# A graph kernel's one-hot compare reads its iota from SBUF instead of PSUM

## The chip, the cores and the metric

The kernel runs on one core of one Trainium2 chip. Its time is the device time of one execution in microseconds. Each comparison gives the median of several runs; the profile is of one further execution with its own time.

## The reference, cut to what matters

```python
x = layernorm(x + L0(x, src, dst))
x = layernorm(x + L1(x, src, dst, edge_weight))

# L0
agg = segment_sum(h[src], dst, num_segments=12500)
z = relu(((1 + eps) * h + agg) @ W1 + b1) @ W2 + b2
z = (z - mean(z, 0)) * rsqrt(var(z, 0) + 1e-5) * gamma + beta
return z + h

# L1  (edge_row = src, edge_col = dst)
support = segment_sum(edge_val[:, None] * x[edge_col], edge_row, num_segments=12500)
return relu(support @ weight)
```

There are 12500 nodes with 256 features in float32 and 212500 edges, sorted by dst. The first layer sums over dst, the second over src.

## The kernel before, in words

Edges are held as pairs of chunks: a pair is 2 x 128 edges, 831 pairs in all, padded to 26 rounds of 32 pairs. The arrays srcT, dstT and wT hold source, target and weight of edge e in partition e of its chunk.

The first phase sums h[src] over dst, tile by tile (98 tiles of 128 nodes). Four engines share it:

- GpSimd gathers. For each chunk an indirect DMA (gather, L551 to L554) reads 128 rows of x by the indices in idx, which is in SBUF, into the ring, a buffer of 32 pairs. After every 8 pairs it copies the self-loop weights beside the rows (selves_of, L565). Every 4 pairs it waits on s_entered (L580), so that it doesn't overwrite rows that TensorE hasn't read.
- SyncE counts landed rows in groups of 8 pairs (L455 to L458, s_landed) and loads the next indices into idx (L461).
- VectorE makes one-hot matrices (ones_of_tile, L892): for each chunk a 128x128 matrix that is 1 where tile base + iota = dst. One instruction does this for n pairs (equal, L898 to L904), 2n x 128 elements in each partition. With these data a tile has three: the pair it shares with the tile before (256 elements), 8 pairs (2048) and a last pair (256). Before a tile's compares VectorE loads ten numbers of the tile from a table into its registers (entry, L379) and waits on s_acc until TensorE is through with the tile two before.
- TensorE multiplies one-hots by gathered rows and adds them up in PSUM (sum_tile, L1284 and L1294). It waits for the one-hots (s_onehot) and for landed rows (s_landed, once at the tile's start for the first half and once in its middle, L1311, for the rest).

Between these, two tiles at a time (a block), TensorE runs the two layers of L0 on earlier tiles, and VectorE does one step of a sort of the edges by src for the second layer (members, L764; places; take; keyed). This sort compares and multiplies large broadcast operands too; its iota, p_iota, stands in PSUM (L222, filled at L938 from iota_f). The compare of ones_of_tile reads the same p_iota.

The order of work on VectorE is written out by hand (block, L1020): members(k), half of keyed, ones_of_tile(2k+1), the other half, z_stats, places, take, ones_of_tile(2k+2). Behind the last tile's compares stand bucket_regions, run_targets and chunk_rows and then z_stats, on which ScalarE and through it TensorE wait.

The setup turns the lists on TensorE, and ScalarE copies them from PSUM to srcT, dstT and wT (L1591). selfT, the weight of self-loops, comes from srcT - dstT = 0 (L931, L933).

The second phase (L618, L1494, L1155) gathers from the first layer's output, after lists_out has put new lists in the same arrays.

Of the kernel before, what the change touches and what calls it, by code (L numbers as in the profile page):

```python
# [6 lines left out]
P = 128  # L7
# [24 lines left out]
BIG = 1 << 20  # L32
# [22 lines left out]
def gnn(nc, x, src, dst, edge_weight, w1, b1, w2, b2, gamma, beta, eps_gin, w3, lists, stage_dram, z_dram, x1_dram, out):  # L55
# [4 lines left out]
    ds = bass.ds  # L60
# [24 lines left out]
    with ctx:  # L85
        def sb(name, shape, dt):
            return ctx.enter_context(nc.sbuf_tensor(name, shape, dt))
# [43 lines left out]
        current = sb("current", [P, 2, COLS], f32)  # L131
        tile_base = sb("tile_base", [P, NT], f32)
        self_next = sb("self_next", [P, RING, 2], f32)
        ranks_f = sb("ranks_f", [P, THIRDS + 1, NB1], f32)
# [504 lines left out]
        def _(dve):  # L639
# [23 lines left out]
            sync()  # L663
            setup(nc.vector.tensor_scalar(ident[:, :], iota_f[:, 0:P], part_f[:, 0:1], None, ALU.is_equal))
            setup(nc.vector.tensor_scalar(after_bf[:, :], iota_f[:, 0:P], part_f[:, 0:1], None, ALU.is_gt))
            setup(nc.vector.tensor_scalar(run_offset[:, :], part_f[:, :], float(SLOTS), None, ALU.mult))
# [97 lines left out]
            def members(k):  # L764
# [6 lines left out]
                nc.vector.tensor_scalar(local_i[:, :], src_k, BUCKET - 1, None, ALU.bitwise_and).then_inc(s_sort, 1)  # L771
                nc.vector.tensor_scalar(pad[:, :], dst_k, float(BIG), None, ALU.is_ge).then_inc(s_sort, 1)
                after(k, 3)
# [4 lines left out]
                nc.vector.scalar_tensor_tensor(out=p_bucket, in0=pad[:, :], scalar=64.0, in1=bucket_i[:, :], op0=ALU.mult, op1=ALU.add).then_inc(s_sort, 1)  # L778
                nc.vector.scalar_tensor_tensor(out=key[:, :], in0=dst_k, scalar=float(BUCKET),
                                               in1=local_i[:, :], op0=ALU.mult, op1=ALU.add).then_inc(s_sort, 1)  # L780
# [111 lines left out]
            def ones_of_tile(j, bank):  # L892
# [5 lines left out]
                def equal(to, at, n):  # L898
                    at = nc.s_assert_within(at, 0, ROWS - n, skip_runtime_bounds_check_because=IN_RANGE)
                    return nc.vector.scalar_tensor_tensor(  # L900
                        out=to.rearrange("p b c n -> p (b c) n"),
                        in0=p_iota.unsqueeze(1).to_broadcast([P, 2 * n, P]), scalar=base,
                        in1=dstT[:, ds(at, n), :].rearrange("p b c -> p (b c)").unsqueeze(2).to_broadcast([P, 2 * n, P]),
                        op0=ALU.add, op1=ALU.is_equal)  # L904

# [24 lines left out]
            dve.wait_ge(s_lists, TURNS)  # L930
            setup(nc.vector.tensor_tensor(selfT[:, :, :], srcT[:, 0:ROWS, :], dstT[:, :, :], ALU.subtract))  # L931
            sync()
# [299 lines left out]
        def _(pe):  # L1232
# [21 lines left out]
            pe.wait_ge(s_const, 4)  # L1254
            pe.wait_ge(s_setup, 9 + 2 * NB)
            for b in range(NB):
                nc.tensor.matmul(p_counts, ones[:, :], below[:, b, :, :].rearrange("p a t -> p (a t)"), start=(b == 0), stop=(b == NB - 1))
            pe.wait_ge(s_setup, 9 + 2 * NB + 2)
            nc.tensor.matmul(p_unsorted, all_ones[:, :], unsorted_p[:, :], start=True, stop=True).then_inc(s_counted, 1)
# [311 lines left out]
        def _(act):  # L1571
# [14 lines left out]
            for to in (srcT, dstT, wT):  # L1586
                for c in range(2):
                    for b0 in range(0, NB, 4):
                        n = min(4, NB - b0)
                        act.wait_ge(s_turned, n_bank + 1)  # L1590
                        nc.scalar.activation(to[:, b0 * P:(b0 + n) * P, c], ps[:, banks[n_bank % 4], 0:n * P], ACT.Copy).then_inc(s_lists, 1)  # L1591
                        n_bank += 1
# [288 lines left out]
```

## Time and profile before

| what | value |
|---|---|
| median of 3 runs | 4394.51 us (4392.71 to 4395.37) |
| the profiled execution | 4392.71 us |
| its span, first to last instruction | 4389.4 us |
| TensorE's mean granted clock | 0.874 |
| busy: PE / DVE / ACT / POOL | 3459.4 / 2607.0 / 411.8 / 3196.9 us |
| share of POOL, DVE and PE in the span | 73%, 59%, 79% |
| first phase's gathers, first and last start | 7.1 and 2113.5 us |
| second phase's gathers, first and last start | 2327.4 and 4346.0 us |

PE is TensorE, DVE VectorE, ACT ScalarE, POOL GpSimd, SP SyncE. A q behind the name (DVEq, SPq) is the engine's own instruction queue: register loads, DMA issues. Shares of the whole span mix two phases with different work, so most of what follows is read from windows of the first. "issue" as a releaser means that the engine waited for nothing that the profile shows.

### The profile page before, as it was taken

To read this page: it belongs to the slowest core of one execution; us is meant where nothing else is said; L and a number is where in the kernel's file an instruction comes from. 1 tells how busy PE (TensorE), PEld (TensorE's weight loads), DVE (VectorE), ACT (ScalarE), POOL (GpSimd) and SP (SyncE) were. 2 spreads that over 40 slices of the span, in tenths; PEclk is the share of its full clock that TensorE was granted. 3 is DMA by queue.
4 is the path that set the end of the run, shared out by engine and by line. 5 is a ranking of instruction groups with operands and counts; after the bars stand their busy time and mean duration, and the time that the engine had idled before them with its cause. 6 is when DMAs were issued, how large, how long until landed. Compare 5 with 4: busy or idle time off the path is not lost.

```text
span 4389.4 us, 67338 instructions
## 1 busy us (share of the span) xinstructions
PE 3459.4 (79%) x16131; PEld 2903.4 (66%) x16132; DVE 2607.0 (59%) x5746; ACT 411.8 (9%) x1055; POOL 3196.9 (73%) x3460
## 2 busy tenths in 40 slices
PE   2788788787878787887635888888888888888887
PEld 2667676666667676666534767776767677767676
DVE  4888787787878787787474344344344344343443
ACT  0000000000000000000151000000000000000001
POOL 6777777777777777777335777777777777777774
PEclk6888898888888898888857999999999999999998
DMA  5344444444444444444583334434434344443433
GB/s 147 114 120 117 120 118 118 121 115 121 116 121 118 119 118 119 121 116 121 160 293 107 113 115 120 118 116 120 119 116 119 115 120 120 119 115 119 119 116 88
DMA packets 305571, 540.71 MB, mean 123 GB/s; under 512 B 85354, under 2 KB 197854, under 8 KB 305518
## 3 DMA queue, kind: packets, MB, share of 16 engines
q0 software_dynamic: 159616, 435.05, 34.5%
q10 hardware_dynamic: 89348, 67.77, 5.0%
q1 hardware_dynamic: 56554, 37.24, 2.9%
q8 instruction: 26, 0.43, 0.0%
q14 instruction: 27, 0.22, 0.0%
HBM read 490.32 MB, written 46.88 MB: 122 GB/s over the span
## 4 chain that ended last, share of the span: by engine, by line
POOL 32%; issue 27%; DVE 24%; DVEq 6%; PE 5%; DMA 3%; ACT 1%; ACTq 1%; POOLq 0%; SPq 0%; PEldq 0%
POOL ring L618 31%; DVE work L888 5%; DVEq L379 5%; PE ps L1494 3%; DVE slot_is L882 3%; DVE work L785 2%; DVE ps L810 2%; DVE place_f L814 2%; POOL ring L552 1%; DVE ones_sb L900 1%; DMA x_dram<-ring 1%; DVE work L885 1%; PE ps L1284 1%; DMA ring<-x_dram,idx 1%; DVE zstats L927 1%
## 5 line engine op out<-in xcount | busy, mean ns | idle before, releaser
L552 POOL DMA_INDIRECT ring<-in_x,idx x1664 | 1585.3, 953 | 503.2 <-issue 474.5
L618 POOL DMA_INDIRECT ring<-x_dram,idx x1616 | 1527.7, 945 | 522.1 <-issue 489.8
L1494 PE MATMUL ps<-ring,work 128*128 x6448 | 1571.6, 405 | 311.9 <-SPq L528 310.9
L1494 PEld LDWEIGHTS ps<-ring,work 128*128 128x128 f32 x6448 | 1302.0, 204 | 548.0 <-issue 352.6
L1155 DVE TENSOR_SCALAR work<-ps,dstT,wT 128x256 f32<-128x256 f32 x1612 | 741.5, 533 | 1148.9 <-PE ps L1494 1053.4
L1284 PE MATMUL ps<-ring,ones_sb 128*128 x3324 | 899.5, 418 | 132.0 <-DVE ones_sb L900 71.0
L1284 PEld LDWEIGHTS ps<-ring,ones_sb 128*128 128x128 f32 x3324 | 676.2, 210 | 284.8 <-issue 185.1
L900 DVE SCALAR_TENSOR_TENSOR ones_sb<-ps,tile_base,dstT 128x256 f32<-128x256 f32 (+1 forms) x294 | 316.1, 1103 | 218.1 <-issue 204.6
L1367 PEld LDWEIGHTS ps<-work 128*128 128x128 f32 x3384 | 414.6, 191 | 15.0 <-DVE work L888 2.7
L1367 PE MATMUL ps<-work 128*128 128x128 f32 x3384 | 415.8, 274 | 1.9 <-DVE work L888 1.9
L1294 PE MATMUL ps<-ring,ones_sb 128*128 x384 | 153.1, 537 | 230.8 <-DVE ones_sb L900 214.0
L885 DVE TENSOR_TENSOR work<-ps,current 128x768 f32<-128x768 f32 x282 | 266.7, 946 | 0.0
L888 DVE TENSOR_TENSOR work<-slot_is,ps 128x768 f32<-128x768 f32 x282 | 265.6, 942 | 0.0
L1294 PEld LDWEIGHTS ps<-ring,ones_sb 128*128 128x128 f32 x384 | 88.2, 255 | 261.1 <-issue 249.5
L1624 ACT ACTIVATE z_pair<-ps,cols 128x256 f32 (+1 forms) x98 | 41.1, 471 | 1493.8 <-DVE zstats L927 1449.0
L1785 ACT ACTIVATE work<-ps 128x512 f32<-128x512 f32 x49 | 29.3, 597 | 1497.1 <-PE ps L1524 1497.1
L882 DVE TENSOR_TENSOR slot_is<-ps,current 128x384 f32<-128x384 f32 x282 | 154.8, 549 | 6.7
L590 POOL DMA_INDIRECT lists<-work,target x47 | 45.1, 959 | 114.0 <-DMA lists<-work,target 70.9
L810 DVE TENSOR_TENSOR ps<-ps,work 128x588 f32<-128x588 f32 x141 | 109.7, 778 | 21.4 <-DVE place_f L814 0.5
L814 DVE TENSOR_REDUCE place_f<-ps 128x12 f32<-128x588 f32 x141 | 108.7, 771 | 20.6
L1534 PE MATMUL ps<-work 128*128 128x256 f32 x392 | 104.4, 391 | 19.7 <-DVE ones_sb L1186 19.6
L1347 PE MATMUL ps<-hidT,w2s 128*128 128x256 f32 x392 | 113.4, 417 | 3.3 <-ACT hidT L1614 3.3
(244 smaller groups left out, 2109.9 us busy)
## 6 DMA issues: line engine op xcount, KB each, us to landing
ring<-in_x,idx POOLq DMA_INDIRECT x1664
ring<-x_dram,idx POOLq DMA_INDIRECT x1616
z_dram<-z_pair ACTq DMA_DIRECT2D x49, 256.0 KB, 3.1
ones_sb<-x_dram ACTq DMA_DIRECT2D x49, 256.0 KB, 3.8
ring<-z_dram SPq DMA_DIRECT2D x24, 512.0 KB, 6.0
ring<-in_x SPq DMA_DIRECT2D x24, 512.0 KB, 7.5
x_dram<-ring ACTq DMA_DIRECT2D x24, 512.0 KB, 3.6
out<-ones_sb ACTq DMA_DIRECT2D x48, 256.0 KB
```

Of the source, the lines that this page charges most:

```text
L379: _, values = nc.values_load_multi_w_load_instructions(table[0:1, ds(j, 1), :].rearrange("a t f -> a (t f)"), engines=[eng.engine], min_va ...
L552: nc.gpsimd.indirect_dma_start(out=ring[:, q, c, :], out_offset=None, in_=x, in_offset=bass.IndirectOffsetOnAxis(ap=idx[:, q, c:c + 1], ax ...
L618: nc.gpsimd.indirect_dma_start(out=ring[:, q, c, :], out_offset=None, in_=x1_dram, in_offset=bass.IndirectOffsetOnAxis(ap=idx[:, q, c:c + ...
L882: nc.vector.tensor_tensor(slot_is[:, q % 2, :, :], p_iota[:, 0:SLOTS].unsqueeze(1).to_broadcast([P, WIDTH, SLOTS]), current[:, 1, mine].un ...
L885: nc.vector.tensor_tensor(of_run[:, q, :, :], p_iota.unsqueeze(1).to_broadcast([P, WIDTH, P]), current[:, 0, mine].unsqueeze(2).to_broadca ...
L888: nc.vector.tensor_tensor(values[:, q, :, :, :], slot_is[:, q % 2, :, :].unsqueeze(3).to_broadcast([P, WIDTH, SLOTS, 2]), p_packed[:, :, m ...
L900: return nc.vector.scalar_tensor_tensor(out=to.rearrange("p b c n -> p (b c) n"), in0=p_iota.unsqueeze(1).to_broadcast([P, 2 * n, P]), sca ...
L1155: last = nc.vector.tensor_scalar(to[:, b, c, :], bucket_nodes, dstT[:, ds(at + b, 1), c], wT[:, ds(at + b, 1), c], ALU.is_equal, ALU.mult)
L1284: last = nc.tensor.matmul(wide, ones_of[:, b, c, :], summands[:, ds((p + b) & (RING - 1), 1), c, :].rearrange("p a d -> p (a d)"), start=F ...
L1294: nc.tensor.matmul(wide, shared_of[bank][:, 0, c, :], summands[:, ds((new + (RING - 1)) & (RING - 1), 1), c, :].rearrange("p a d -> p (a d)"),
L1367: last = nc.tensor.matmul(p_pack, of_run[:, q, c, :], values[:, q, c, :, :].rearrange("p n f -> p (n f)"), start=(q == 0 and c == 0), stop ...
L1494: last = nc.tensor.matmul(to[:, t * D:(t + 1) * D], ones_of[:, b, c, t * P:(t + 1) * P], ring[:, ds((p + b) & (RING - 1), 1), c, :].rearra ...
```

## The change

The compare gets its operands in the other roles. Before, it forms iota + base and compares with dst. After, dstT holds the negated targets, the compare forms -dst + base and compares with -iota, and -iota is a new array minus_iota in SBUF, made once in the setup. The other edits follow from the sign: ScalarE's copy into dstT gets scale -1, selfT adds instead of subtracting, the sort's test for padding and its key use the negated value, and TensorE's counts of setup instructions rise by one. The second phase's lists are copied as before.

```diff
+        minus_iota = sb("minus_iota", [P, P], f32)
...
+            setup(nc.vector.tensor_scalar(minus_iota[:, :], iota_f[:, 0:P], -1.0, None, ALU.mult))
...
-                nc.vector.tensor_scalar(pad[:, :], dst_k, float(BIG), None, ALU.is_ge).then_inc(s_sort, 1)
+                nc.vector.tensor_scalar(pad[:, :], dst_k, -float(BIG), None, ALU.is_le).then_inc(s_sort, 1)
...
-                nc.vector.scalar_tensor_tensor(out=key[:, :], in0=dst_k, scalar=float(BUCKET),
+                nc.vector.scalar_tensor_tensor(out=key[:, :], in0=dst_k, scalar=-float(BUCKET),
...
                     return nc.vector.scalar_tensor_tensor(
                         out=to.rearrange("p b c n -> p (b c) n"),
-                        in0=p_iota.unsqueeze(1).to_broadcast([P, 2 * n, P]), scalar=base,
-                        in1=dstT[:, ds(at, n), :].rearrange("p b c -> p (b c)").unsqueeze(2).to_broadcast([P, 2 * n, P]),
-                        op0=ALU.add, op1=ALU.is_equal)
+                        in0=dstT[:, ds(at, n), :].rearrange("p b c -> p (b c)").unsqueeze(2).to_broadcast([P, 2 * n, P]),
+                        scalar=base, in1=minus_iota[:, :].unsqueeze(1).to_broadcast([P, 2 * n, P]), op0=ALU.add, op1=ALU.is_equal)
...
-            setup(nc.vector.tensor_tensor(selfT[:, :, :], srcT[:, 0:ROWS, :], dstT[:, :, :], ALU.subtract))
+            setup(nc.vector.tensor_tensor(selfT[:, :, :], srcT[:, 0:ROWS, :], dstT[:, :, :], ALU.add))
...
-            pe.wait_ge(s_setup, 9 + 2 * NB)
+            pe.wait_ge(s_setup, 10 + 2 * NB)
...
-                        nc.scalar.activation(to[:, b0 * P:(b0 + n) * P, c], ps[:, banks[n_bank % 4], 0:n * P], ACT.Copy).then_inc(s_lists, 1)
+                        nc.scalar.activation(to[:, b0 * P:(b0 + n) * P, c], ps[:, banks[n_bank % 4], 0:n * P], ACT.Copy,
+                                             scale=-1.0 if to is dstT else 1.0).then_inc(s_lists, 1)
```

The one place where an instruction is added is VectorE's setup. There stood in a row, before (iota_f is the row 0 to 255, part_f the partition's number, ident the identity):

```order
L662 CAST work<-work 1x99
L664 TENSOR_SCALAR ident<-iota_f,part_f 128x128
L665 TENSOR_SCALAR after_bf<-iota_f,part_f 128x128
L666 TENSOR_SCALAR run_offset<-part_f 128x1
L667 MEMSET ones_bf 128x128
```

and now:

```order
L663 CAST work<-work 1x99
L665 TENSOR_SCALAR ident<-iota_f,part_f 128x128
L666 TENSOR_SCALAR minus_iota<-iota_f 128x128
L667 TENSOR_SCALAR after_bf<-iota_f,part_f 128x128
L668 TENSOR_SCALAR run_offset<-part_f 128x1
```

The new multiply stands behind the identity. Everywhere else the engines' orders differ in line numbers alone (by one or two), and in the operands of the compare. On VectorE, at a tile's compares, it read ps (p_iota), tile_base and dstT:

```order
L900 SCALAR_TENSOR_TENSOR ones_sb<-ps,tile_base,dstT 128x512
L916 UNCONDITIONAL_BRANCH
L900 ISA
L900 SCALAR_TENSOR_TENSOR ones_sb<-ps,tile_base,dstT 128x2048
L900 ISA
L900 SCALAR_TENSOR_TENSOR ones_sb<-ps,tile_base,dstT 128x256
```

and now reads dstT, tile_base and minus_iota, in the same place and number:

```order
L902 SCALAR_TENSOR_TENSOR ones_sb<-dstT,tile_base,minus_iota 128x512
L917 UNCONDITIONAL_BRANCH
L902 ISA
L902 SCALAR_TENSOR_TENSOR ones_sb<-dstT,tile_base,minus_iota 128x2048
L902 ISA
L902 SCALAR_TENSOR_TENSOR ones_sb<-dstT,tile_base,minus_iota 128x256
```

## Rows read from the trace of the kernel before

**Rows 1.** the page, section 5: ... xcount | busy us, mean ns | idle before, releaser.

```profile
L552 POOL DMA_INDIRECT ring<-in_x,idx x1664 | 1585.3, 953 | 503.2 <-issue 474.5
...
L900 DVE SCALAR_TENSOR_TENSOR ones_sb<-ps,tile_base,dstT 128x256 f32<-128x256 f32 (+1 forms) x294 | 316.1, 1103 | 218.1 <-issue 204.6
```

**Rows 2.** the chain of waits in order of time: start us, us, what; first and last block.

```profile
275.27 2.94 DVEq L379
...
2075.61 2.91 DVEq L379
```

**Rows 3.** the list of waits: us in total, times, longest us.

```profile
POOL ring L552 <- issue: 474.5, 1560, 0.3
...
PE ps L1294 <- DVE ones_sb L900: 214.0, 51, 6.0
DVE ones_sb L900 <- issue: 204.6, 97, 3.6
...
PE ps L1284 <- SPq L458: 46.6, 4, 43.6
```

**Rows 4.** the gathers (L552) in one window: us, busy (x), PEclk, DMA, GB/s.

```profile
100.00:2114.00 2014.00, 1519.81 (x1600) 0.87 0.42 118
```

**Rows 5.** the groups of VectorE by shape, columns as in rows 1.

```profile
L900 DVE SCALAR_TENSOR_TENSOR ones_sb<-ps,tile_base,dstT 128x2048 f32<-128x2048 f32 x98 | 230.3, 2350 | 4.9
...
L900 DVE SCALAR_TENSOR_TENSOR ones_sb<-ps,tile_base,dstT 128x256 f32<-128x256 f32 x196 | 93.9, 479 | 213.2 <-issue 204.6 <-PE ps L1267 8.6
...
L845 DVE SCALAR_TENSOR_TENSOR taken<-run_at,part_f,many 128x50 f32<-128x50 f32 x47 | 12.5, 265 | 0.0
```

**Rows 6.** timeline of the setup: start us, us, engine, line, op [idle before].

```profile
44.77 0.95 POOL L552 DMA_INDIRECT ring<-in_x,idx  x1 [0.30 <-issue]
44.95 2.02 DVE L931 TENSOR_TENSOR selfT<-srcT,dstT 128x1792 f32<-128x1792 int32 x1
46.02 1.76 POOL L552 DMA_INDIRECT ring<-in_x,idx  x1 [0.30 <-issue]
47.00 2.03 DVE L933 SCALAR_TENSOR_TENSOR selfT<-selfT,wT 128x1792 f32<-128x1792 f32 x1
...
48.09 1.76 POOL L552 DMA_INDIRECT ring<-in_x,idx  x1 [0.30 <-issue]
```

**Rows 7.** timeline of the setup, VectorE and GpSimd near 22 us.

```profile
21.51 2.02 DVE L682 TENSOR_TENSOR ones_sb<-ones_sb 128x1792 f32<-128x1792 int32 x1 [1.74 <-DMA ones_sb<-in_dst]
21.96 2.39 POOL L552 DMA_INDIRECT ring<-in_x,idx  x1 [0.30 <-issue]
```

**Rows 8.** timeline of one block, near 1015 us.

```profile
1015.14 0.61 DVE L793 TENSOR_TENSOR work<-work 128x882 bf16<-128x882 bf16 x1
...
1015.44 1.13 POOL L552 DMA_INDIRECT ring<-in_x,idx  x1 [0.30 <-issue]
```

**Rows 9.** timeline of the same block, the three compares of one tile.

```profile
1007.31 3.27 DVE L900 SCALAR_TENSOR_TENSOR ones_sb<-ps,tile_base,dstT 128x256 f32<-128x256 f32 x3 [3.37 <-issue]
...
1009.19 0.95 POOL L552 DMA_INDIRECT ring<-in_x,idx  x1 [0.30 <-issue]
```

**Rows 10.** timeline near the end of the first phase.

```profile
2073.33 0.95 POOL L552 DMA_INDIRECT ring<-in_x,idx  x1 [0.30 <-issue]
...
2076.55 0.49 SPq L461 DMA_DIRECT2D idx<-srcT  x1
...
2105.13 1.90 PE L1284 MATMUL ps<-ring,ones_sb 128*128 x8
...
2111.27 0.60 PE L1267 MATMUL ps<-x_pair,self_term 128*128 128x256 f32 x2
...
2113.54 0.95 POOL L552 DMA_INDIRECT ring<-in_x,idx  x1 [0.30 <-issue]
```

**Rows 11.** timeline of TensorE in tile 97.

```profile
2153.75 1.90 PE L1284 MATMUL ps<-ring,ones_sb 128*128 x8
```

**Rows 12.** timeline of the setup, VectorE near 16 us.

```profile
15.93 1.15 DVE L674 CAST work<-ones_sb 128x1792 f32<-128x1792 int32 x1 [4.22 <-DMA ones_sb<-in_dst]
```

More of the change, by code:

```diff
@@ L1254, in _ @@
             pe.wait_ge(s_const, 4)
-            pe.wait_ge(s_setup, 9 + 2 * NB)
+            pe.wait_ge(s_setup, 10 + 2 * NB)
             for b in range(NB):
                 nc.tensor.matmul(p_counts, ones[:, :], below[:, b, :, :].rearrange("p a t -> p (a t)"), start=(b == 0), stop=(b == NB - 1))
-            pe.wait_ge(s_setup, 9 + 2 * NB + 2)
+            pe.wait_ge(s_setup, 10 + 2 * NB + 2)
             nc.tensor.matmul(p_unsorted, all_ones[:, :], unsorted_p[:, :], start=True, stop=True).then_inc(s_counted, 1)
```

## The prediction, made before the changed kernel was run

> **What bounds the kernel now.** I read the page first. The changed compare is L900, 294 instructions with a mean of 1103 ns [rows 1]. All of it belongs to the first phase, the sum over the 98 tiles, which fills a little less than half of the span of 4389.4 us; the second phase reads nothing that the change touches.
>
> Next I asked who paces that phase. The chain of waits has an entry of about 2.8 us for the table load (L379) once per block of two tiles; the first regular one starts at 275.27 us and the last at 2075.61 us, 42 blocks later [rows 2]. That is 42.87 us for a block. In the list of waits, VectorE's 204.6 us before L900 in 97 pieces are no wait for another engine: they are the table load itself, which stands ahead of the compares. TensorE is the one that waits, 214.0 us, for the one-hots of L900 [rows 3]. VectorE sets the pace today.
>
> GpSimd is nearly as tight. Its idle time is 1560 gaps of at most 0.3 us, the fixed gap between two gathers [rows 3]. The window from 100 to 2114 us holds 1600 gathers [rows 4], so 1.259 us each with the small copies among them. A block needs 212500 edges / 128 per gather / 49 blocks = 33.88 gathers, or 42.65 us. That is 99.5% of the 42.87: GpSimd has 0.2 us of room per block, and anything that costs it more makes it the bound. TensorE waits for landed rows (releaser SPq L458) only 46.6 us in four pieces [rows 3], so today the ring of gathered rows is ahead of the use.
>
> **What the change does to one instruction.** The order on every engine is the same but for one added multiply in the setup. What differs is where the compare reads: before, the iota comes from PSUM (p_iota) and dstT from SBUF; after, both tensors come from SBUF (dstT and minus_iota). The lengths stay: 256, 2048 and 256 elements for a tile.
>
> Its own duration first. L900 takes 2350 ns with 2048 elements and 479 with 256 [rows 5], so 1792 elements take 1871 ns and 0.21 us is fixed. With both tensors in SBUF, L933 takes 2.03 us for 1792 elements (and L931 2.02) [rows 6], so 0.16 us is fixed there. The 0.05 us between them can be the base that L900 reads as a pointer, or the PSUM read. L845, all in SBUF with a pointer, takes 265 ns for 50 elements [rows 5], 0.21 us fixed, though it also writes out a sum. I take 0 change, with bounds of minus 0.05 us and nothing.
>
> Now its neighbour. Three places in the setup have a long VectorE instruction with two SBUF inputs beside the gathers. L931 runs from 44.95 to 46.97 us; the gather that starts at 46.02 takes 1.76 us instead of 0.95. L933 runs from 47.00 to 49.03; the gather at 48.09 takes 1.76 us [rows 6]. L682 runs from 21.51 to 23.53; the gather at 21.96 takes 2.39 us [rows 7]. One rule fits all three: the gather needs something 0.13 us after its start (0.13 is fitted to the first) and gets it when the VectorE instruction ends. 46.97 - 46.15 = 0.82 us, measured 0.81. 49.03 - 48.22 = 0.81, measured 0.81. 23.53 - 22.09 = 1.44, measured 1.44. A short one in the middle of the phase fits too: L793 ends at 1015.75, the gather of 1015.44 takes 1.13 us, 0.18 more than usual [rows 8]. The gap between gathers doesn't swallow the delay: from 46.02 to 48.09 is 2.07 us = 1.25 + 0.82. And the opposite case: L900, with one input in PSUM, runs from 1007.31 to 1010.58 us, and the gather of 1009.19 inside it takes 0.95 us [rows 9]. So a second SBUF input is what stops a gather, and the change gives it to the longest VectorE instruction of the phase.
>
> One inference of the Trainium skill speaks against this: SBUF — State Buffer, section "Who interferes with whom", says that descriptor generation needs the write interface of the port pair that VectorE and GpSimd share, while a two-input tensor operation takes only its read interface, and reports a probe in which tensor_tensor did not stall a DMA. By that the sum would be 0 (rival A); the rows above disagree, with 0.81, 0.81 and 1.44 us.
>
> **The price of one tile.** The 2.35 us compare is longer than the 1.25 us from gather to gather, so every one catches a gather. If the gathers' needs fall evenly, the first one in the window comes 0 to 1.25 us after its beginning, and the delay is 2.35 less that: 1.10 to 2.35 us, mean 1.73. A 256-element compare (0.48 us) can hold a gather too. The one in front only shifts the need that the long one catches next: in total 1.62 - r if the need falls r into the first 0.52 us, 2.87 - r otherwise, again 1.73 in the mean. The one behind starts just before the long one ends (three compares of 0.48, 2.35 and 0.48 us fill 3.27 us [rows 9]), and I take it that the held gather goes first; if not, it adds 0.39 us a tile.
>
> **The sum.** By blocks: 42.65 + 2 x 1.73 = 46.1 us for GpSimd against 42.87 for VectorE, so GpSimd becomes the bound, and the other two get 3.2 us of waiting per block. Over the phase:
> - The phase hangs on tile 95: the one-hots of tile 97 wait for its end (s_acc), and behind them stands VectorE's work on regions and targets, which the other engines wait for. Tiles 0 to 95 hold about 816 pairs, so the 1632nd gather is the last they need. It starts at 2073.33 us, and its group has landed by the index load that SyncE issues at 2076.55 [rows 10]. 96 tiles' delays lie ahead of it: 96 x 1.73 = 166 us. The first two fall while the ring fills for the first time; they count, since TensorE waits for that fill.
> - Absorbed: what TensorE has left of tile 95 behind its last wait for landed rows runs from 2105.13 to 2111.87 us, 6.7 us [rows 10]. The tile could end at 2076.55 + 6.7 = 2083.3 and ends at 2111.9. This lead of 28.6 us is used up before anyone waits.
> - 166 - 28.6 = 137 us later.
> - Tile 97 needs the 1664th gather, which starts at 2113.54 us; with 98 x 1.73 = 169 us and 3.2 us to land it is there at 2286, and TensorE comes to that half of the tile at 2153.75 + 137 = 2291 [rows 10, 11]. Nothing is added, with 5 us of room.
>
> The other edits: ScalarE's copies of dstT with scale -1, and the changed signs and operations, are the same instructions with another constant, 0. The added multiply of 128x128 lies between L845's 265 ns and the 479 ns of 256 elements [rows 5]; it stands behind the identity that TensorE's first transposes wait for, and ahead of 4.22 us in which VectorE idles for the load of dst [rows 12], so it costs nothing; uncovered it would be those 0.3 to 0.5 us. TensorE's count goes from 9 to 10 with it, without effect.
>
> The profiled execution took 4392.7 us, its span 4389.4; the median of the runs is 4394.5, 1.8 more. 4392.7 + 137 + 1.8: **4531 us**, 3.1% slower.
>
> **Bounds.** If the rhythm of the blocks locks the phases, the delay is anywhere in 1.10 to 2.35 us a tile: 4472 to 4592 us. A lock over all tiles is unlikely, for a block's 33.88 gathers are no whole number; from 1.45 to 2.0 us it is 4505 to 4558.
>
> **Rivals.**
> - A: no gather is held. For: no row shows a compare that rereads one row of minus_iota with both inputs in SBUF; L933 reads plain rows. Against: rows 6 and 7. Time: 4394 us, no change.
> - B, on the other side: no gather is held, and the 0.05 us was the PSUM read. Three compares a tile, 98 tiles: 15 us off VectorE's path; GpSimd's 42.65 us a block and the lead of 28.6 us leave room for it. It decides if both conditions hold: 4380 us, faster. Against: rows 6, and L845's 0.21 us.
> - C: the held gather is let in only after the short compare behind the long one. For: it is queued directly behind, starting before the long one ends. Against: no row; no such pair is in the trace. 96 x 0.39 = 37 us more: 4568 us.
> - D: whichever comes first keeps the other out for its whole length, the gather the compare too. Then a compare starts at a gather's end, and the next gather's need comes 0.43 us later (1.25 + 0.13 - 0.95): 2.35 - 0.43 = 1.92 us a tile, 96 x 1.92 - 28.6 = 156, so 4551 us. Against: L931 starts 0.18 us into the gather of 44.77 and takes the usual 2.02 us [rows 6]. The Trainium skill (SBUF — State Buffer, "Who interferes with whom") says that whoever issues first gets the shared pair for the whole instruction; this row shows a gather that kept nothing from VectorE 0.18 us after its start.
>
> **How the numbers follow.** Forecast 76%, C 8%, D 6%, A 6%, B 4%. A difference under 0.2% (9 us) can't be told from none here. The range leaves out A, B and the ends of a phase lock: below, the forecast with 1.33 us a tile (4493); above, C with 10 us of the same (4578). Slower 0.90, same 0.06, faster 0.04.
>
> **What the profile after would show.** The compare of 2048 elements still at about 2350 ns. The gathers of the first phase with a mean of about 1055 ns instead of 953 (169 us / 1664): one of 2.0 to 3.3 us beside each long compare, the others at 946. A block of 46 us instead of 42.87. TensorE waiting for landed rows (SPq L459) in place of one-hots, and VectorE waiting for TensorE's tile ahead of L902. The second phase as long as now. The prediction is wrong if the gathers stay at 946 beside the compare (A, B), if VectorE's compares grow by more than 0.1 us (D), if the blocks stay at 42.9 although gathers are long, or if their excess is well off 1.73 us a tile.

## The result, and the profile after

The changed kernel takes 4500.7 us (median of 4 runs, 4498.1 to 4507.7) against 4394.7 us: a ratio of 1.0245, 95% interval 1.0227 to 1.0263. That is slower by 106 us, inside the forecast range of 4493 to 4578 and 30 us short of the forecast 4531. The profiled execution took 4496.8 us, its span is 4494.7 us, the mean granted clock of TensorE 0.875 (before 0.874).

The kernel before has 4394.7 us here and 4394.5 above, because one more of its runs counts. From the page after: engines on the chain that ended last, and the costliest groups (line, engine, operation, out<-in, count | busy us, mean ns | idle time before them, what ended most of it).

```profile
POOL 60%; issue 22%; PE 8%; DVE 5%; DMA 3%; DVEq 1%; ACT 1%; POOLq 1%; ACTq 0%; SPq 0%; PEldq 0%
...
L553 POOL DMA_INDIRECT ring<-in_x,idx x1664 | 1714.9, 1031 | 502.8 <-issue 473.2
L619 POOL DMA_INDIRECT ring<-x_dram,idx x1616 | 1527.6, 945 | 517.9 <-issue 488.2
...
L1285 PE MATMUL ps<-ring,ones_sb 128*128 x3324 | 936.2, 431 | 393.7 <-SPq L459 358.5
```

In the page before, the line of the chain was:

```profile
POOL 32%; issue 27%; DVE 24%; DVEq 6%; PE 5%; DMA 3%; ACT 1%; ACTq 1%; POOLq 0%; SPq 0%; PEldq 0%
```

VectorE's share (DVE and DVEq) fell from 30% to 6%, and GpSimd's rose from 32% to 60%. The gathers of the first phase (L553) went from 953 to 1031 ns beside [rows 1], 129.6 us in all; those of the second phase (L619) stay at 945 ns. The changed compare, by shape:

```profile
L902 DVE SCALAR_TENSOR_TENSOR ones_sb<-dstT,tile_base,minus_iota 128x2048 f32<-128x2048 f32 x98 | 231.8, 2365 | 4.4
...
L902 DVE SCALAR_TENSOR_TENSOR ones_sb<-dstT,tile_base,minus_iota 128x256 f32<-128x256 f32 x196 | 94.7, 483 | 221.4 <-issue 188.8 <-PE ps L1268 32.6
```

It cost 2350 and 479 ns [rows 5]: the compare itself has hardly changed, and its neighbour on GpSimd pays. The list of waits (us in total, times, longest):

```profile
POOL ring L553 <- issue: 473.2, 1556, 0.3
...
PE ps L1285 <- SPq L459: 358.5, 66, 47.1
...
DVE ones_sb L902 <- issue: 188.8, 94, 3.5
DVE runs_i L821 <- ACT ranks_f L1674: 153.7, 43, 38.0
...
DVE ones_sb L902 <- PE ps L1268: 32.6, 4, 17.1
PE ps L1295 <- DVE ones_sb L902: 27.9, 8, 5.6
```

TensorE waited 214.0 us for one-hots and 46.6 for landed rows [rows 3]; now it is 27.9 and 358.5. Between 100 us and the end of the phase GpSimd has its fixed gaps of 0.3 us and, as before, next to nothing else (12.0 us of waiting for TensorE in all, 10.8 before). It has become the bound.

From here on, a gather's need is the moment 0.13 us behind its recorded start, and its position is its distance from the start of the long compare: a need at +0.21 comes 0.21 us after that start. A gather is held by what it takes over 0.95 us.

Now three tiles of the block loop, an odd, an even and an odd one, with the long compare and the gathers that meet it (timeline of after: start us, us, engine, line, operation [idle before]):

```profile
779.23 2.35 DVE L902 SCALAR_TENSOR_TENSOR ones_sb<-dstT,tile_base,minus_iota 128x2048 f32<-128x2048 f32 x1
779.33 3.08 POOL L553 DMA_INDIRECT ring<-in_x,idx  x1 [0.30 <-issue]
...
898.30 2.40 DVE L902 SCALAR_TENSOR_TENSOR ones_sb<-dstT,tile_base,minus_iota 128x2048 f32<-128x2048 f32 x1
898.38 0.95 POOL L553 DMA_INDIRECT ring<-in_x,idx  x1 [0.30 <-issue]
899.63 1.89 POOL L553 DMA_INDIRECT ring<-in_x,idx  x1 [0.30 <-issue]
...
915.70 1.19 POOL L553 DMA_INDIRECT ring<-in_x,idx  x1 [0.31 <-issue]
916.12 2.35 DVE L902 SCALAR_TENSOR_TENSOR ones_sb<-dstT,tile_base,minus_iota 128x2048 f32<-128x2048 f32 x1
917.19 2.10 POOL L553 DMA_INDIRECT ring<-in_x,idx  x1 [0.30 <-issue]
```

The same place of an even tile in the kernel before, where the first input is in PSUM:

```profile
836.38 2.35 DVE L900 SCALAR_TENSOR_TENSOR ones_sb<-ps,tile_base,dstT 128x2048 f32<-128x2048 f32 x1
836.47 0.95 POOL L552 DMA_INDIRECT ring<-in_x,idx  x1 [0.30 <-issue]
837.73 0.95 POOL L552 DMA_INDIRECT ring<-in_x,idx  x1 [0.30 <-issue]
```

The two gathers stand where those of 898.38 and 899.63 stand in the kernel after; the second one is not held here.

In each of the held gathers, the end of the long compare plus 0.82 us (0.95 - 0.13) is the gather's end: 779.23 + 2.35 + 0.82 = 782.40, measured 782.41; 898.30 + 2.40 + 0.82 = 901.52, measured 901.52; 916.12 + 2.35 + 0.82 = 919.29, measured 919.29. The rule of [rows 6, 7] holds as it was set down, with one thing those rows could not show. The gather that starts 0.10 us into the compare is held for 2.13 us (3.08 - 0.95). The one that starts 0.08 us into it isn't held at all, and the compare takes 2.40 instead of 2.35. So the window in which a gather is held doesn't open with the compare's recorded start, but about 0.22 us behind it (a need at +0.21 passes, one at +0.23 is held). The traces of all eight kernels of this document whose long compare reads SBUF twice, uncut, bear it out: 173 needs between +0.06 and +0.21 pass, and all 756 between +0.24 and +2.20 are held to the compare's end within 0.06 us. (Up to +0.04 the short compare in front can hold one.)

The phase ends as follows, in the timeline near the last gather that tile 95 needs, the 1632nd:

```profile
2199.68 1.94 POOL L553 DMA_INDIRECT ring<-in_x,idx  x1 [0.30 <-issue]
...
2203.74 0.49 SPq L462 DMA_DIRECT2D idx<-srcT  x1
...
2204.19 3.56 PE L1285 MATMUL ps<-ring,ones_sb 128*128 x8 [4.94 <-SPq L459]
...
2217.41 0.60 PE L1268 MATMUL ps<-x_pair,self_term 128*128 128x256 f32 x2
2218.25 3.27 DVE L902 SCALAR_TENSOR_TENSOR ones_sb<-dstT,tile_base,minus_iota 128x256 f32<-128x256 f32 x3 [17.05 <-PE ps L1268]
```

Beside [rows 10], that gather starts 126.4 us later (2199.68 - 2073.33), and tile 95 ends 106.1 us later (2218.0 against 2111.9). The gathers of the second phase, from the view of their line, in after and then in before (count: min/median/max ns, first and last start us; forms):

```profile
L619 POOL DMA_INDIRECT ring<-x_dram,idx x1616: 942/946/962, 2433.5 to 4452.0; - x180
```

```profile
L618 POOL DMA_INDIRECT ring<-x_dram,idx x1616: 942/946/962, 2327.4 to 4346.0; - x180
```

The first starts 106.1 us later and the last 106.0. The whole loss stands at the end of tile 95, and nothing is added or given back behind it.

### The profile page after: what moved, and what is told of

Its sections match the earlier page's. It is cut to its first block, busy times and chain, and to the rows that moved or that the text cites. A ratio compares the mean times of both kernels' runs of the same rounds, so it can differ in the third digit from the quotient of the medians.

```text
span 4494.7 us, 67339 instructions
## 1 busy us (share of the span) xinstructions
PE 3470.9 (77%) x16131; PEld 2917.1 (65%) x16132; DVE 2621.8 (58%) x5747; ACT 413.3 (9%) x1055; POOL 3326.1 (74%) x3460
## 4 chain that ended last, share of the span: by engine, by line
POOL 60%; issue 22%; PE 8%; DVE 5%; DMA 3%; DVEq 1%; ACT 1%; POOLq 1%; ACTq 0%; SPq 0%; PEldq 0%
POOL ring L619 30%; POOL ring L553 29%; PE ps L1495 3%; PE ps L1285 2%; DMA x_dram<-ring 1%; DMA ring<-x_dram,idx 1%; PE ps L1368 1%; DVE work L890 1%; DVEq L380 1%; DMA z_dram<-z_pair 1%; DMA ring<-in_x,idx 1%; DVE work L887 0%; ACT ring L1726 0%; POOL ring L566 0%; DVE slot_is L884 0%
## 5 line engine op out<-in xcount | busy, mean ns | idle before, releaser
L553 POOL DMA_INDIRECT ring<-in_x,idx x1664 | 1714.9, 1031 | 502.8 <-issue 473.2
L619 POOL DMA_INDIRECT ring<-x_dram,idx x1616 | 1527.6, 945 | 517.9 <-issue 488.2
L1285 PE MATMUL ps<-ring,ones_sb 128*128 x3324 | 936.2, 431 | 393.7 <-SPq L459 358.5
L902 DVE SCALAR_TENSOR_TENSOR ones_sb<-dstT,tile_base,minus_iota 128x256 f32<-128x256 f32 (+1 forms) x294 | 318.4, 1110 | 225.8 <-issue 188.8
L1368 PEld LDWEIGHTS ps<-work 128*128 128x128 f32 x3384 | 430.8, 198 | 17.7 <-DVE work L890 2.8
L1368 PE MATMUL ps<-work 128*128 128x128 f32 x3384 | 428.9, 280 | 2.0 <-DVE work L890 2.0
L1452 PE MATMUL ps<-ident,ones_sb 128*128 128x128 f32 x196 | 48.0, 427 | 85.4 <-DVE ones_sb L1079 68.4
```

The lines of the kernel that those rows point to most:

```text
L553: nc.gpsimd.indirect_dma_start(out=ring[:, q, c, :], out_offset=None, in_=x, in_offset=bass.IndirectOffsetOnAxis(ap=idx[:, q, c:c + 1], ax ...
L619: nc.gpsimd.indirect_dma_start(out=ring[:, q, c, :], out_offset=None, in_=x1_dram, in_offset=bass.IndirectOffsetOnAxis(ap=idx[:, q, c:c + ...
L902: return nc.vector.scalar_tensor_tensor(out=to.rearrange("p b c n -> p (b c) n"), in0=dstT[:, ds(at, n), :].rearrange("p b c -> p (b c)"). ...
L1285: last = nc.tensor.matmul(wide, ones_of[:, b, c, :], summands[:, ds((p + b) & (RING - 1), 1), c, :].rearrange("p a d -> p (a d)"), start=F ...
L1368: last = nc.tensor.matmul(p_pack, of_run[:, q, c, :], values[:, q, c, :, :].rearrange("p n f -> p (n f)"), start=(q == 0 and c == 0), stop ...
```

## The experiments

Below, "held time per tile" is worked out from all gathers of the trace that meet a tile's three compares: what they take over 945 ns, divided by 98. Before it is 0.01 us, after 1.33. "Excess" is the same over all 1664 gathers: 12.9 us before, 142.4 after. The part of it away from the compares is 12 to 14 us in most kernels.

### Is it the second SBUF input?

The changed kernel with -iota in PSUM and all else as changed (the second phase's lists get their sign back):

```diff
-                        scalar=base, in1=minus_iota[:, :].unsqueeze(1).to_broadcast([P, 2 * n, P]), op0=ALU.add, op1=ALU.is_equal)
+                        scalar=base, in1=p_iota.unsqueeze(1).to_broadcast([P, 2 * n, P]), op0=ALU.add, op1=ALU.is_equal)
...
-            setup(nc.vector.tensor_copy(p_iota, iota_f[:, 0:P]))
+            setup(nc.vector.tensor_copy(p_iota, minus_iota[:, :]))
```

> The changed kernel with one thing taken back: the negated iota stands in PSUM (p_iota is filled with it, and the sort's current is negated to match), so the compare has one input in SBUF and one in PSUM again. Roles, signs and the scale -1 stay. Theory (a second SBUF input holds the gathers): the gathers beside the long compare are back at 946 ns, their mean at about 953 ns, and the time is that of before, 4395 us within 10. Rival (the swapped roles or the signs cost the time): it stays at about 4500 us.

Measured: 4394.3 us, ratio 0.9998 [0.9987, 1.0008]; excess 13.6 us.

The opposite, the kernel before with nothing but its iota read from SBUF:

```diff
-                        in0=p_iota.unsqueeze(1).to_broadcast([P, 2 * n, P]), scalar=base,
+                        in0=iota_f[:, 0:P].unsqueeze(1).to_broadcast([P, 2 * n, P]), scalar=base,
```

> The kernel before with one thing changed: the compare reads iota_f in SBUF as its first input in place of p_iota in PSUM; dstT stays positive and the second input, nothing is negated. Theory: 4500 us within 15, gathers' mean about 1030 ns, each long compare holding one gather by about 1.3 us. Rival (it matters which of the two comes second, the one-row iota or dst): the gathers are held less or more than in the changed kernel, and the time is off 4500 by over 20 us.

Measured: 4501.2 us, ratio 1.0242 [1.0222, 1.0262]; excess 142.7 us, 1.34 us a tile. Where the iota lies is the whole of the change: signs, roles, ScalarE's scale and the added multiply cost nothing that can be told. The gathers' group of each kernel's page shows it, first with -iota in PSUM, then with iota in SBUF:

```profile
L553 POOL DMA_INDIRECT ring<-in_x,idx x1664 | 1586.1, 953 | 502.8 <-issue 471.5
```

```profile
L552 POOL DMA_INDIRECT ring<-in_x,idx x1664 | 1715.2, 1031 | 504.3 <-issue 472.1
```

### Which compare holds them?

The kernel before, with iota from SBUF for the long compare alone, and then for the short ones alone:

```diff
+                        in0=(iota_f[:, 0:P] if n == BATCH else p_iota).unsqueeze(1).to_broadcast([P, 2 * n, P]), scalar=base,
```

```diff
+                        in0=(p_iota if n == BATCH else iota_f[:, 0:P]).unsqueeze(1).to_broadcast([P, 2 * n, P]), scalar=base,
```

> The kernel before; only the long compare (2048 elements) reads iota_f in SBUF, the two of 256 elements keep p_iota in PSUM. Theory: nearly the whole loss, for the long one catches a gather every time: 4490 to 4510 us. If the short compares carry a part of their own (a hold of up to 0.3 us each, or a hold that lasts through the one behind the long one), the time is 10 to 30 us under that of the run with all three.

> The kernel before; only the two short compares (256 elements) read iota_f in SBUF, the long one keeps p_iota in PSUM. Theory: a window of 0.48 us less about 0.2 at its start catches one gather in four, by 0.14 us in the mean: 98 x 2 x 0.03 = 6 us of gathers' time, of which the lead takes all, so 4395 us within 8. Rival (any two-input compare costs the gathers about the same): 4440 us or more.

Measured: long alone 4502.7 us, ratio 1.0244 [1.0224, 1.0264], excess 138.4 us, 1.28 us a tile; short alone 4395.8 us, ratio 1.0002 [0.9992, 1.0012], excess 18.0 us, 0.04 us a tile. The long compare does it. With the short ones alone the 1632nd gather starts at 2080.7 us, 7.4 later than before, and the run isn't longer: the lead swallows it.

### When is the held gather let in?

The changed kernel with the long compare as two of 1024 elements, one queued behind the other:

```diff
-                equal(heads_of[bank], head, BATCH)
+                for part in range(0, BATCH, BATCH // 2):
+                    equal(heads_of[bank][:, part:part + BATCH // 2], head + part, BATCH // 2)
```

> The changed kernel with the long compare cut into two of 1024 elements each, both with two SBUF inputs. They last about 1.28 us each and follow each other without a gap. Theory (a held gather goes as soon as the instruction that holds it ends, even with the next one queued): a gather let in between the halves has its successor's need 1.25 us later, about where the second half ends, so a tile costs the gathers 0.4 to 0.8 us instead of 1.33, and the time is 4410 to 4445 us. Rival C of the prediction (the hold lasts on through an instruction that is queued directly behind): 1.3 to 1.5 us a tile as before, 4500 us or more.

Measured: 4421.5 us, ratio 1.0054 [1.0035, 1.0074]; excess 53.4 us, 0.41 us a tile, a block of 43.43 us. The timeline of one tile, first half of the long compare and the gather in it:

```profile
734.16 1.28 DVE L902 SCALAR_TENSOR_TENSOR ones_sb<-dstT,tile_base,minus_iota 128x1024 f32<-128x1024 f32 x1
734.84 1.43 POOL L553 DMA_INDIRECT ring<-in_x,idx  x1 [0.30 <-issue]
```

734.16 + 1.28 + 0.82 = 736.26, and the gather ends at 736.27. The second half starts 0.08 us before the first one ends, also has both inputs in SBUF, and does not keep the gather out. A held gather goes in at the seam between two queued instructions, and is not held on by the second. Cut in two, the compare costs 23.5 us over the kernel before on the same chip instead of 106, though VectorE works 0.2 us more per tile.

### Does the position of the compare set the price?

The held times are not spread evenly. From tile 28 on, 20 of 35 even tiles read like the one at 898.30 (0.95 us held) and 17 of 35 odd tiles like the one at 916.12 (0.24 + 1.15 us). A hold ends with the compare, so it sets the gathers' phase anew, and the next tile's compare comes a fixed stretch of VectorE's work later: 17.83 us from the even to the odd tile in the median, 24.87 from the odd to the next even one. The next four kernels move that stretch. Each fills an unused array on VectorE ahead of the compares. First once, 448 elements, in every tile:

```diff
+                if not (isinstance(j, int) and j == 0):
+                    dve.wait_ge(s_idle, j * 1)
+                nc.vector.memset(idle[:, :], 0.0).then_inc(s_idle, 1)
                 equal(shared_of[bank], shared, 1).then_inc(s_onehot, 1)
```

> The changed kernel with a memset of 448 elements (about 0.45 us with its wait) on VectorE ahead of each tile's three compares; nothing reads what it writes. Theory (the blocks are locked to the gathers' cadence, so that in most even tiles the next need falls 1.46 us after the long compare's start): the lock keeps its place against what comes before the memset, the long compare starts 0.45 us later in the cadence, and the hold per tile grows from 1.33 by 0.2 to 0.45 us: 4520 to 4545 us, the gathers' excess over 945 ns up from 142 to 165 to 185 us. Rival (no lock; the mean of 1.33 is what an even spread gives): hold unchanged at 1.33 us within 0.1, and the time within 10 us of 4500, for VectorE has 2 us of waiting per block to hide the memsets.

Measured: 4508.8 us, ratio 1.0250 [1.0230, 1.0270]; 1.32 us held per tile, even to odd 17.85 us. My expectation of more held time missed, because the long compare hardly moved. Measured from the end of VectorE's work ahead of the fill, it starts only 0.09 us later in even tiles and 0.07 in odd ones (medians). The fill, 0.43 us long, runs while VectorE's queue branches and sets registers for the compares; the starts of the first short compare and the long one, 0.53 us apart without it, are 0.28 apart with it. The unchanged hold and the time within 10 us are what the rival forecast, but a kernel whose compares keep their place can't tell the two apart: the run tells nothing of the phase.

Then two fills of 560 elements, the second waiting for the first:

```diff
+                if not (isinstance(j, int) and j == 0):
+                    dve.wait_ge(s_idle, j * 2)
+                nc.vector.memset(idle[:, :], 0.0).then_inc(s_idle, 1)
+                dve.wait_ge(s_idle, j * 2 + 1)
+                nc.vector.memset(idle[:, :], 0.0).then_inc(s_idle, 1)
                 equal(shared_of[bank], shared, 1).then_inc(s_onehot, 1)
```

> The same with two memsets of 560 elements, about 1.25 us in all, one whole step of the gathers' cadence. Theory of the lock: the long compare stands at the same place against the gathers as without them, so the hold per tile is back at 1.3 to 1.4 us; what remains is that VectorE's own block is 2.5 us longer, 42.87 + 2.5 = 45.4 us, which is above the gathers' 45.0 and so paces: 4510 to 4535 us. Rival (a later compare simply holds longer): the hold is above that of the run with 0.45 us.

Measured: 4518.6 us, ratio 1.0278 [1.0258, 1.0298]; excess 153.9 us, 1.43 us per tile, but with even and odd tiles changed over: median 1.97 us in even tiles, 1.13 in odd ones; distances 18.76 and 25.93 us. The time is as expected (4510 to 4535 us) and the mean hold close to it (1.3 to 1.4). But the rival's sign, more held than with one fill (1.32), came too, so the mean doesn't decide between them; the odd tiles speak against the rival, for there the later compare holds less.

Then the same before odd tiles alone, once with two fills of 470 elements and once with two of 250:

```diff
+                if bank == 1:
+                    if not (isinstance(j, int) and j == 1):
+                        dve.wait_ge(s_idle, j - 1)
+                    nc.vector.memset(idle[:, :], 0.0).then_inc(s_idle, 1)
+                    dve.wait_ge(s_idle, j)
+                    nc.vector.memset(idle[:, :], 0.0).then_inc(s_idle, 1)
```

> The changed kernel with idle work (two memsets of 470 elements, each waited for) on VectorE ahead of the odd tiles' compares only. New theory (every hold lines the gathers up with the end of a compare, so the next compare's place against them follows from VectorE's own distance from the even tile's long compare to the odd tile's): that distance is 17.84 us in the changed kernel, where the odd tile costs 1.40 to 1.44 us, and 18.74 us in the run with 1.25 us of memsets, where it costs 1.15. With 470 elements it comes to about 18.57 us; the gather's need then falls 0.15 us behind the long compare's start, passes in the 0.08 to 0.22 us before the window opens, and the next one is held about 0.95 us. Odd tiles 0.95 to 1.15 us, even tiles about 1.2 as before, gathers' excess down from 142 to 120 to 130 us, and the time falls to 4480 to 4492 us although 0.7 us of useless work a block is added. Rival (the hold is an even spread, or it grows with a later compare): excess 140 us or more, time 4500 us or more.

> The same with two memsets of 250 elements, so with less idle work. By the new theory the distance comes to about 18.2 us, the need falls about 0.5 us behind the long compare's start, and the odd tile costs 1.7 to 1.9 us: excess 150 to 162 us, time 4506 to 4522 us, slower than with the longer memsets. Rival (added work costs what it takes, or nothing): a time between that of the changed kernel and that of the run with 470 elements.

Measured with 470: 4522.5 us, ratio 1.0287 [1.0269, 1.0304]; distance 18.54 us, odd tiles 2.10 us held in the median (mean 1.89), even ones 0.95. Two odd tiles of it, the long compare and the gather that starts in it:

```profile
928.02 2.34 DVE L904 SCALAR_TENSOR_TENSOR ones_sb<-dstT,tile_base,minus_iota 128x2048 f32<-128x2048 f32 x1
928.12 3.06 POOL L555 DMA_INDIRECT ring<-in_x,idx  x1 [0.30 <-issue]
...
1062.15 2.40 DVE L904 SCALAR_TENSOR_TENSOR ones_sb<-dstT,tile_base,minus_iota 128x2048 f32<-128x2048 f32 x1
1062.23 0.95 POOL L555 DMA_INDIRECT ring<-in_x,idx  x1 [0.30 <-issue]
1063.48 1.89 POOL L555 DMA_INDIRECT ring<-in_x,idx  x1 [0.30 <-issue]
```

Measured with 250: 4514.1 us, ratio 1.0267 [1.0249, 1.0284]; distance 18.26 us, odd tiles 1.83 us in the median (mean 1.63), even ones 0.95. One odd tile:

```profile
840.51 2.35 DVE L904 SCALAR_TENSOR_TENSOR ones_sb<-dstT,tile_base,minus_iota 128x2048 f32<-128x2048 f32 x1
840.87 2.81 POOL L555 DMA_INDIRECT ring<-in_x,idx  x1 [0.30 <-issue]
```

The second fell where it was expected in excess (152.2 us) and time, but it was to be slower than the first and is 8 us faster. Its time also lies between 4500.7 and 4522.5, as its rival had it. The first did not fall where it was expected: I had expected 0.95 to 1.15 us in the odd tiles and a shorter run, and got the dearest position, with the excess (160.9 us) and the time that its rival forecast. I had carried the phase over from the kernel with two fills of 560, whose even tiles let their gather in elsewhere. Worked out from the changed kernel's own phase it comes out. There the odd tile's need lies at -0.42 + 0.13 = -0.29 us from the compare's start. A compare that comes 0.43 us later (18.26) sees it at -0.72, and the next one, 1.25 later, at +0.53: held for 2.35 - 0.53 = 1.82 us, measured 1.83. One that comes 0.71 us later (18.54) sees -1.00 and then +0.25: held for 2.10 us, measured 2.10. That reckoning is made after the run, and the tile at 1062.15 shows how thin the edge is: its gather starts at +0.08 instead of +0.10 and 0.95 us are held instead of 2.11. The four distances together speak for the fixed phase: moved by 0, 0.43, 0.71 and 0.93 us, the odd tiles are held 1.41, 1.83, 2.10 and 1.13 us in the median. A hold that simply grows with a later compare fits the first three and not the last, though there the even tiles' phase had changed as well. So these runs support the fixed phase; of the two aimed at it, one hold was forecast and one was not. Aiming a compare at the cheap side wants the phase to 0.02 us, and I did not have it to 0.1.

### Who paces each kernel?

VectorE's table loads for the next tile issued earlier, beside other VectorE work, once on the changed kernel and once on the kernel before (the same edit):

```diff
+                loaded = entry(dve, 2 * k + 1)
                 after(k, 9)
...
-                ones_of_tile(2 * k + 1, 1)
+                ones_of_tile(2 * k + 1, 1, odd)
+                even = entry(dve, 2 * k + 2)
...
-                ones_of_tile(2 * k + 2, 0)
+                ones_of_tile(2 * k + 2, 0, even)
```

> The changed kernel with VectorE's two table loads of a block issued earlier, each behind a long instruction (the sort's 1764-element compare, and the compares of the odd tile), so that they no longer stand in VectorE's path; by the trace of before this takes up to 1.0 and 3.4 us of idle time off VectorE's block. Theory (the changed kernel is paced by GpSimd): VectorE's path doesn't matter; only what is left of the lead over the gathers (8 us) and a changed place in the cadence (hold 0.95 to 1.7 us a tile) can move the time: 4470 to 4530 us. Rival (VectorE still paces most blocks, which are 42.6 to 42.7 us long there, as in the kernel before): 4 us a block less, 4300 to 4400 us.

> The kernel before with the same two table loads issued earlier. Theory (before the change VectorE paces, GpSimd needs 42.65 us a block against 42.87 and is 28.6 us ahead at the end): VectorE's block drops below GpSimd's, and the gain stops where the lead is used up: 28.6 us at tile 95 less what the landing in groups costs, so 4366 to 4376 us, with TensorE waiting for landed rows. Rival (GpSimd has room, VectorE is the only bound): 49 blocks x 3 to 4.4 us less, 4180 to 4250 us. Rival (the loads only look idle): 4395 us.

Measured on the changed kernel: 4520.4 us, ratio to before 1.0279 [1.0258, 1.0299]; excess 156.8 us, 1.44 us a tile. VectorE's path is shorter, and the loss against before on the same chip is 122 us instead of 106, for the compares met the gathers at another phase. GpSimd paces it.

Measured on the kernel before: 4384.0 us against 4400.6 on the same chip, ratio 0.9965 [0.9952, 0.9979]. It is 0.35% faster than the kernel before, and this confirms that GpSimd had next to no room there: over 41 blocks the median is 40.9 us, but seven blocks exceed 47 us and the mean is 42.65, what 33.88 gathers take. The expected time lay below that, because I had counted on gathers as early as before and on a lead of 28.6 us: the 1632nd starts 8.4 us later (2081.7), and the lead is smaller (below). Two waits grew in its list: TensorE's for landed rows, 46.6 us in 4 pieces before, and VectorE's for the ranks that ScalarE copies behind the end of a tile on TensorE, 74.0 us before:

```profile
PE ps L1289 <- SPq L458: 271.8, 59, 45.1
DVE runs_i L823 <- ACT ranks_f L1677: 213.6, 43, 39.4
```

## Why the prediction came out as it did

**What bounds the kernel before** was right: VectorE at 42.87 us a block, GpSimd 0.2 us behind it. Moving the table load gained 0.35% and no more, which is that narrow room.

**The mechanism** was right: a second SBUF input holds the gather that needs something 0.13 us after its start until the compare ends. The two kernels that exchange only iota's place show it in both directions. The Trainium skill (SBUF — State Buffer, "Who interferes with whom") says that a VectorE instruction with two SBUF inputs contends with a GpSimd instruction that reads SBUF. The trace agrees, with 1.33 us a tile. The Trainium skill (same page and section) also infers that a tensor_tensor does not stall a DMA's descriptor generation. By that alone the changed kernel would have run in 4395 us, and it ran in 4501; but the gather also reads its indices (idx) from SBUF, so the first rule covers the hold, and no run here tells whether the writing of descriptors is held too.

**The duration of the compare**, taken as unchanged: 2365 ns against 2350, and 483 against 479. The 15 ns are those of the compares that a gather's need has passed into, 2.40 instead of 2.35 us.

**The mean hold of 1.73 us a tile** is the term that was mis-sized: the trace has 1.33, or 126.4 us at the 1632nd gather instead of 166. Two parts of it can be told apart.
- The window. Held from 0.22 us behind the start on, each compare offers less. With needs spread evenly over 1.25 us, a need between -0.30 and +0.22 us from the long compare's start costs a tile 1.10 less its position, for the next need, 1.25 us later, is held to the end at +2.35 (0.88 to 1.40, mean 1.14; what the short compare in front holds is in it), and one between +0.22 and +0.95 costs 2.35 less its position (1.40 to 2.13, mean 1.765). The mean is (0.52 x 1.14 + 0.73 x 1.765) / 1.25 = 1.505 us. So 0.225 us a tile, 22 us in all, is the late opening. The prediction had it open with the compare's recorded start; none of its rows had a gather that started so near to an instruction's start.
- The phase. From 1.505 to 1.33 us, 17 us in all, is that the needs are not spread evenly. More than half of the even tiles sit at nearly the cheapest position there is (+0.18 to +0.22; 0.95 us in the median, with the stretched compare), the odd ones in the middle (1.41). The prediction named such a lock and gave it no weight, since 33.88 gathers are no whole number. That step failed. A locked block is VectorE's own path, 42.73 us in the median, and carries 32 gathers, 1.88 fewer than its tiles use. The ring's stock of rows falls until TensorE has to wait. Then comes a long block: 6 of 41 exceed 47 us (one of 58.7 us, from the even tile's compare at 754.41 to the next one's at 813.06), and the phase falls back into the same lock. 41 blocks x 1.88 x 1.25 us = 96 us, and the blocks' mean of 44.98 lies (44.98 - 42.73) x 41 = 92 us over their median. The fraction goes into rare long blocks, not into the phase.

**The lead of 28.6 us** was too large by 7.5. The prediction took what TensorE has left of tile 95 behind its last group of landed rows as 6.7 us, from the matmuls at 2105.13. But in the profile after, TensorE waits for that group ahead of the first half of the tile already [4.94 <-SPq L459] and ends 14.3 us behind the landing (2203.74 to 2218.0). The index load marks the landing; the place of the wait in the order of TensorE's work says how much stands behind it. The tile before could have ended at 2076.55 + 14.3 = 2090.8, so the lead was 21.1 us. So 126.4 later for the gather, 0.8 more to the landing (4.06 against 3.22 us: that gather is itself held), less 21.1, is 106.1 us. This sum closes by its making, for the 14.3 us are read from the profile after. Most of them stand in the profile before too: there the same work of TensorE runs from 2099.62 to 2111.87, 12.25 us. Of the other 2.0, 0.45 lie between the landing and the first matmul, and 1.6 are the clock: behind its wait TensorE's first eight matmuls take 3.56 us with a granted clock of 0.56 (2204.0 to 2207.8), which is for the most part the lower level of 1.2 GHz, and before, without a wait, 2.00 us at 1.00 (2099.6 to 2101.6).

The two misses have opposite signs, 40 us too much held and 7.5 us too little paid, and their difference with the 0.8 is the 31 us between 137 and 106. As a forecast of the time the prediction was near, in part by luck: with the hold as measured and the lead of 28.6 us as it was taken, the time would be 4493 us, the lower end of the range. As a sum it leaned on an average that the kernel doesn't run.

**The signs it named.** TensorE waits for landed rows: yes, 358.5 us. VectorE waits for TensorE's tile ahead of L902: only four times, 32.6 us; most of it stands at L821, behind the ranks that ScalarE copies when a tile is done, 153.7 us against 74.0. The gathers' mean: 1031 ns, not 1055. A block of 46 us: 44.98 in the mean, and hardly one that long. Gathers of up to 3.3 us: 3.08 at most, 0.22 below, the window again. Tile 97 adds nothing: right, the second phase starts 106.1 us later, just as tile 95 ends. The setup's multiply costs nothing: right.

**The rivals.** A and B (no gather held) fall with the profile after. C (held on through the short compare behind) falls with the three tiles shown, where the gather ends 0.82 us behind the long compare and not 0.39 later, and with the split compare. D (the gather keeps the compare out for its whole length) falls too: the 98 long compares average 15 ns over the old ones, and the one that met a gather's need at +0.21 was stretched by 0.05 us. The Trainium skill (SBUF — State Buffer, "Who interferes with whom") says of VectorE's 2-port modes that whoever issues first has the shared pair for the whole instruction. Here the compare does keep the gather out to its end, while the gather keeps the compare out for at most 0.07 us of its own 0.95.

**What stays open.** What in the gather takes the short need, and why the window opens 0.22 us behind the recorded start, are not told by these runs; that an instruction's record begins before its reads do would fit, and is only argued. So would a short need: the compare isn't stretched by a need up to +0.16, by 0.02 us at +0.18, 0.05 at +0.21 and 0.06 to 0.07 at +0.22, as if the gather used what they share for some 0.07 us (an estimate from these four). Whether a compare aimed at the cheap side in both tiles would bring the held time to 0.95 us stays untested: the one attempt, with 470 elements, fell on the dear side.

## What to carry to other kernels

On a kernel whose GpSimd issues gathers back to back, keep one input of every long VectorE instruction out of SBUF, or cut the instruction: a held gather is let in at each seam. When two periodic streams collide, and a collision delays one of them to the end of the other's work, do not take the mean over an even spread: each collision sets the phase of the next one, so take the fixed distances from the trace and walk a few periods. And read the slack of a transfer from the place of the wait in the consumer's order, not from the last work that follows.

## What the runs showed of the hardware

- A VectorE instruction with both tensors in SBUF holds an indirect gather from 0.22 us behind its recorded start to its end. Need at +0.21: not held, and the instruction takes 2.40 instead of 2.35 us. Need at +0.23: held for 2.13 us. With one input in PSUM nothing is held (0.01 us a tile). So 0.02 us of phase decide over 1.2 us of GpSimd.
- Between two such instructions that are queued back to back, and overlap by 0.08 us in the records, the gather is let in: two of 1.28 us cost 0.41 us a tile where one of 2.35 cost 1.33.
- A fill on VectorE that takes 0.43 us in the trace moved the long compare behind it by 0.07 to 0.09 us, for it ran while the engine's queue was branching and setting registers; two fills, the second waiting for the first, moved it by 0.98 (medians, from the end of the work ahead).
- TensorE's first eight matmuls behind an idle stretch of 4.94 us took 3.56 us at a granted clock of 0.56, and the same eight without such a stretch 2.00 us at 1.00.
